# Moving the per-tile FFN jobs inside an attention loop, on one core

## The edit

Only the steps of the jobs move. The jobs of the odd tiles of the wide chunks come one or two steps later, so that down stands in the second step of the following chunk. Tiles 10 to 13 start one step later, and their hqT and down stand among the jobs of the next tile: y, xqT, gate, up at steps 195, 199, 201, 203 for tile 10, then its hqT at 209 between y (207) and xqT (211) of tile 11, and its down at 217 behind up (215) of tile 11. Tile 14's first four jobs come one step later; its hqT and down stay at 254 and 255, and the down of tile 13 now stands at 253. GpSimd's two instructions for each layer norm are put in the new order.

```diff
@@ -86,15 +86,16 @@
                14: ("q", 256), 16: ("u", 1), 18: ("q", 512), 20: ("u", 2), 22: ("q", 1024), 24: ("u", 3),
                26: ("q", 1536), 28: ("w2", 0), 30: ("gate", 0), 32: ("up", 0), 33: ("down", 0)}
 
+
     TAIL = KT - 1
     WIDE, DENSE = KT - 6, KT - 2
     EVEN = {"y": 3, "xqT": 7, "gate": 9, "up": 11, "hqT": 15, "down": 17}
-    ODD = {"y": 18, "xqT": 22, "gate": 24, "up": 26, "hqT": 30, "down": 31}
+    ODD = {"y": 19, "xqT": 23, "gate": 25, "up": 27, "hqT": 31, "down": 33}
     TILE_AT = {t: (BEGIN[t // 2 + 1], ODD if t % 2 else EVEN) for t in range(WIDE)}
     for t in range(WIDE, DENSE):
-        TILE_AT[t] = (BEGIN[WIDE // 2 + 1] + LAG + 12 * (t - WIDE),
-                      {"y": 0, "xqT": 4, "gate": 5, "up": 7, "hqT": 10, "down": 11})
-    TILE_AT[DENSE] = (BEGIN[-2] + LAG, {"y": 0, "xqT": 4, "gate": 6, "up": 8, "hqT": 12, "down": 13})
+        TILE_AT[t] = (BEGIN[WIDE // 2 + 1] + LAG + 1 + 12 * (t - WIDE),
+                      {"y": 0, "xqT": 4, "gate": 6, "up": 8, "hqT": 14, "down": 22})
+    TILE_AT[DENSE] = (BEGIN[-2] + LAG, {"y": 1, "xqT": 5, "gate": 7, "up": 9, "hqT": 12, "down": 13})
     JOB_AT = {at: (kind, i, None) for at, (kind, i) in PREP_AT.items()}
     for t, (base, offsets) in TILE_AT.items():
         JOB_AT |= {base + d: (kind, 0, t) for kind, d in offsets.items()}
@@ -359,9 +360,13 @@
                 pool.tensor_tensor(r.rstd[:, which:which + 1], r.ve[:, :], minus_half[:, :],
                                    ALU.pow).then_inc(rstd_ready, 1)
 
-            for tile in range(TAIL):
-                for which in range(3):
-                    rstd(ROWS[tile % 2], which)
+            for at in sorted(JOB_AT):
+                kind, _, tile = JOB_AT[at]
+                if tile is not None and kind == "y":
+                    rstd(ROWS[tile % 2], 0)
+                    rstd(ROWS[tile % 2], 1)
+                elif tile is not None and kind == "down":
+                    rstd(ROWS[tile % 2], 2)
             for which in range(3):
                 rstd(ROWS[TAIL % 2], which)
```

## The program it belongs to

```python
# attention without softmax: x is (1, 2048, 128), 16 heads of 8
x_proj = jax.nn.silu(x @ W1 + b1)
u, v, q, k = jnp.split(x_proj, 4, axis=-1)
scores = jnp.einsum('bqhd,bkhd->bhqk', qh, kh)
attn = jax.nn.silu(scores) / S
av = jnp.einsum('bhqk,bkhd->bqhd', attn, vh).reshape(B, S, D)
y = _layernorm(av * u, gamma, beta) @ W2 + b2
x = _layernorm(x + y)
# FFN with blockwise fp4 quantisation (blocks of 16) of x, h and the three weights
gate = fp4_linear(x, w_gate)          # 128 -> 352
up = fp4_linear(x, w_up)
h = jax.nn.silu(gate) * up
x = _layernorm(x + fp4_linear(h, w_down))
```

## The kernel as it stood

| | us |
|---|---|
| median of 3 runs | 524.06 (523.19 to 524.69) |
| profiled execution | 523.96 |
| its span | 522.2 |
| PE busy | 502.7 (96%) |
| ScalarE (ACT) busy | 490.9 (94%) |
| VectorE (DVE) busy | 212.3 (41%) |
| GpSimd (POOL) busy | 56.6 (11%) |

### One profiled run, no edit

How to read it: one execution, slowest core, us unless ns; L and a number is a source line. 1 busy time by engine, 2 the same in 40 slices (tenths; PEclk the granted TensorE clock), 3 DMA queues, 4 the chain that set the end, 5 groups by cost and what they waited for, 6 DMA issues and landing times.

```text
span 522.2 us, 20050 instructions
## 1 busy us (share of the span) xinstructions
PE 502.7 (96%) x9054; PEld 265.5 (51%) x9056; DVE 212.3 (41%) x624; ACT 490.9 (94%) x557; POOL 56.6 (11%) x148
## 2 busy tenths in 40 slices
PE   8899999999999999999999999999999999999996
PEld 5454334444444434444443444444477777777753
DVE  5447742332433432243433432243434354544344
ACT  5899999999999999999999999999999999999920
POOL 7700001010010101001010100001010110101010
PEclk9899999999999999999999999999999999999999
DMA  7831450000000000000000000000000000000000
GB/s 186 203 94 48 107 141 4 1 8 3 6 3 1 8 2 8 3 1 8 2 8 1 8 1 8 3 3 8 1 9 4 9 9 5 9 3 9 4 8 6
DMA packets 15155, 12.38 MB, mean 24 GB/s; under 512 B 1783, under 2 KB 14718, under 8 KB 15070
## 3 DMA queue, kind: packets, MB, share of 16 engines
q1 hardware_dynamic: 14088, 9.44, 6.9%
q0 software_dynamic: 688, 1.40, 1.1%
q10 hardware_dynamic: 294, 0.26, 0.2%
HBM read 1.92 MB, written 1.05 MB: 6 GB/s over the span
## 4 chain that ended last, share of the span: by engine, by line
ACT 50%; PE 32%; issue 13%; DVE 2%; POOL 1%; DMA 1%; POOLq 0%; DVEq 0%; ACTq 0%
ACT attn L601 50%; PE ps L371 30%; PE ps L385 2%; DMA q_stack<-parts 1%; POOL rstd_b L359 1%; PE ps L414 0%; DVE stats_b L764 0%; ACT feat L601 0%; POOL ve_b L358 0%; DVE mv_b L766 0%; ACT v_sb L601 0%; DVE x_b L769 0%; DVE x1p_b L774 0%; DVE xn_b L742 0%; DVE xn_b L743 0%
## 5 line engine op out<-in xcount | busy, mean ns | idle before, releaser
L601 ACT ACTIVATE attn<-ps 128x1024 f32<-128x1024 f32 x512 | 478.8, 1191 | 3.4 <-PE ps L371 3.1
L371 PE MATMUL ps<-attn,v_pad 128*32 128x256 f32 (+1 forms) x5120 | 274.5, 341 | 0.4 <-ACT attn L601 0.3
L371 PE MATMUL ps<-q_stack,k_stack 64*128 64x256 bf16 (+1 forms) x2560 | 174.1, 251 | 10.9 <-ACT attn L601 1.4
L371 PEld LDWEIGHTS ps<-attn,v_pad 128*32 128x32 f32 x5120 | 132.4, 109 | 80.4 <-issue 38.9
L371 PEld LDWEIGHTS ps<-q_stack,k_stack 64*128 64x128 bf16 x2560 | 78.5, 94 | 135.1 <-ACT attn L601 90.6
L358 POOL TENSOR_TENSOR ve_a<-mv_a,eps_col 128x1 f32<-128x1 f32 x24 | 4.6, 191 | 264.2 <-DVE mv_a L766 264.2
L814 DVE TENSOR_TENSOR gate_a<-gate_a,ps 128x352 f32<-128x352 f32 x8 | 4.2, 522 | 55.4 <-PE ps L371 55.4
L358 POOL TENSOR_TENSOR ve_b<-mv_b,eps_col 128x1 f32<-128x1 f32 x24 | 4.6, 192 | 175.6 <-DVE mv_b L766 175.6
L814 DVE TENSOR_TENSOR gate_b<-gate_b,ps 128x352 f32<-128x352 f32 x7 | 3.7, 522 | 47.0 <-PE ps L371 47.0
L371 PE MATMUL ps<-zeros 128*128 128x512 bf16 (+1 forms) x63 | 16.1, 403 | 1.3 <-DVE zeros L835 1.2
L701 DVE CAST parts<-feat 128x512 bf16<-128x512 f32 (+1 forms) x10 | 3.7, 373 | 26.8 <-ACT feat L601 26.8
(11 more groups left out here) (152 smaller groups left out, 346.9 us busy)
## 6 DMA issues: line engine op xcount, KB each, us to landing
q_stack<-parts SPq DMA_DIRECT2D x18, 128.0 KB, 2.4
k_stack<-parts SPq DMA_DIRECT2D x15, 128.0 KB, 3.5
x_sb<-in_L_attn_x SPq DMA_DIRECT2D x3, 256.0 KB, 4.6
k_stack<-zeros SPq DMA_DIRECT2D x6, 128.0 KB, 4.8
q_stack<-zeros SPq DMA_DIRECT2D x6, 128.0 KB, 2.9
k_stack<-parts SPq DMA_DIRECT2D x9, 64.0 KB, 2.1
q_stack<-parts SPq DMA_DIRECT2D x9, 64.0 KB, 2.9
out<-x_a SPq DMA_DIRECT2D x8, 64.0 KB, 1.6
```

Source lines behind the costliest of these rows:

```text
L371: return pe.matmul(to, lhsT, rhs, start=start, stop=stop, skip_group_check=True)
L601: return act.activation(to, frm, ACT.Silu, **kw)
```

## Measured

The edit cost 0.64% of the run time.

The changed kernel takes 527.62 us (median of four, 526.93 to 528.21) against 524.05 us. The ratio is 1.0064, with a 95% interval of 1.0043 to 1.0085: slower by 3.6 us. The profiled execution took 526.93 us, its span was 525.1 us, 2.9 us over the 522.2 us of the kernel before, so it shows 2.9 us of the 3.6 us.

What follows compares the result with a forecast made beforehand. The prediction took ScalarE to set the pace where the change acts; 2.1 + 0.7 + 1.0 - 1.28 = 2.5 us longer gave 526.6 us, range 524.5 to 528.4, with chance 0.76 of slower by over 0.3%.

Steps and rivals of the forecast that it cites:

- The bank wait at step 210: Narrow chunks: the product waits for VectorE to copy tile 10's h transposes after tile 11's y job; adds 2.1 us.
- The wait for tile 12's gate at step 226: Narrow chunks: the product waits for tile 12's gate, whose Silu stands behind an activation of step 226; about 0.7 us more.
- The end: Tile 13's output work (2.1 us) precedes tile 14's copy of h, so its down and zu come 1.0 us later than possible.
- The gain at tile 14: Step 242: tile 14's y, one step later, finds zu ready, which removes ScalarE's only narrow-chunk gap, 1.28 us.
- The odd tiles of the wide chunks: Wide chunks: ScalarE has no gap there, so moving the odd tiles gives nothing.
- The strongest way to the other side: TensorE is far enough ahead that bank waits cost ScalarE nothing; only the 1.28 us gain counts, giving 522.8 us.

## Looking back

### Why the prediction was right, and which of its terms were mis-sized

**The main cause.** The change makes the kernel 3.6 us slower (524.05 to 527.62 us) because TensorE's product at step 210, the first of a chunk, needs a PSUM bank that still holds tile 10's transposed h. The change put these transposes at step 209, behind tile 11's y job at step 207. VectorE takes its work in order and copied them only after that job, at 413.92 us, though they were made by 411.4 us; TensorE waited 2.77 us, and ScalarE, which sets the pace, ran dry for 2.13 us. With only VectorE's order altered, so that it copied the transposed h inside the y job, and all of TensorE's steps and banks as they were, that gap was gone and the kernel took 524.61 us against 524.22 us of the kernel before. With only tile 11's y one step earlier the gap was 0.29 us and the time 524.54 against 523.73 us. By the Trainium skill, "PSUM — Partial Sum Buffer", section "Engine vs sequencer instructions", VectorE's queue is strictly first in, first out; the trace agrees with that, by the 2.5 us that the made transposes lay waiting.

**The bank wait at step 210, forecast at 2.1 us.** The first profile of the changed kernel gave 2.13 us. The forecast held because it followed VectorE's whole y job (7.2 us from TensorE's y to xn) and counted how many activations ScalarE had left. What it missed is that the wait has a second price. In a second profile of the same changed kernel the granted clock was 0.50 (1.2 GHz) behind the wait, the 32 products took 1.94 us instead of 1.08, and ScalarE lost 3.40 us at this place. The Trainium skill, "TensorE: Matmul & The Clock Gate", section "HAM oscillation — how this bites in real kernels", tells of matmuls that start at the lower clock after TensorE has waited; two of the three profiles with the 2.77 us wait agree, with 0.50, and the third does not, with 1.00.

**The wait for tile 12's gate at step 226, forecast at 0.7 us.** The product there needs the bank that holds the gate's result until ScalarE's Silu has taken it. The gap was 0.68 us, and another of 0.22 us followed, around the job up of step 227, probably because TensorE had not caught up: 0.90 us. With this gate alone one step earlier, at 224, both were gone. The time does not measure them (526.46 against 524.22 us), for in that profile the clock fell behind the wait at step 210.

**The end, forecast at 1.0 us.** This term was mis-sized. The forecast had tile 13's output work, 2.1 us, ahead of VectorE's copy of tile 14's h, and zu, the input of tile 15's y, 1.0 us later than it could be. The order is there, and the work took 2.15 us (498.42 to 500.57; the forecast had read its 2.1 us from the same work of tile 14). But zu starts 2.15 us behind ScalarE's last activation instead of 1.72: that is 0.43 us. Measured from ScalarE's end, the copy was finished 1.09 us later than before (501.09 us against an end at 501.99, where it had been 497.47 against 499.45). TensorE's down, which reads the copy, had stood 0.72 us behind it at its own step in the kernel before (498.19 us) and now followed after 0.06 us (501.15 us). This slack of 0.66 us, which the term left out, took up the rest.

**The gain at tile 14, 1.28 us.** It was right: this move (tile 14's y, xqT, gate and up one step later) made alone in the kernel before gave 522.84 against 524.22 us. In the changed kernel 0.16 to 0.19 us of it is lost again at the same place, because the product of step 242 waits 0.65 us for tile 12's down of step 241, whose first VectorE operation stands behind the quantisation of tile 13's h.

**The odd tiles of the wide chunks, forecast to give nothing.** That was right: between 60 and 400 us ScalarE is busy for 340 of 340 us in the changed kernel, and the stretch from its 65th to its 341st attention activation is as long as before within 0.1 us.

**The sum.** Forecast were 2.1 + 0.7 + 1.0 - 1.28 = 2.5 us, measured 3.6 us. The table compares what the profiles show with the medians. The visible sum is ScalarE's gaps in the narrow chunks plus the time from its last attention activation to zu, less the same of the kernel before; the measured one is the difference of medians in the same comparison, uncertain by 0.5 to 1.1 us to either side.

| kernel | visible, us | measured, us |
|---|---|---|
| changed, clock 1.00 behind the wait | 2.37 | 3.57 |
| changed, clock 0.50 behind the wait | 3.60 | 3.20 |
| changed, tile 12's gate one step earlier (clock 0.50) | 2.59 | 2.24 |
| changed, tile 10's copy inside the y job | 0.23 | 0.39 |
| changed, tile 11's y one step earlier | 0.51 | 0.81 |
| changed, tile 10's copy inside the y job, tile 12's gate one step and tile 13's down three steps earlier | -0.52 | -0.69 |
| before, tile 14's first four jobs one step later | -1.29 | -1.38 |

The changed kernel's two medians, 3.57 and 3.20 us above the kernel before, lie between its two profiles, 2.37 us at the full clock and 3.60 us at the lower one; the errors of the other terms nearly cancel (2.5 us forecast, 2.37 us visible at the full clock). So the clock, which the forecast left out, is the best account of the missing 1.1 us, with two limits. The two profiled executions took the same 526.93 us: the one at full clock behind the wait had met the lower clock in the preparation, at 17 to 20 us, and started 1.40 us later into the narrow chunks (0.76 us of this came with the lower clock, 0.64 us before it), so the first row of the table lacks this. And half of the executions of the kernel before meet the lower clock somewhere too. The mean granted clock of each execution tells: in profiles with such a stretch before ScalarE's last activation it is 0.997 or below, in those without 0.998 or more. All 11 executions of the changed kernel lie at 0.997 or below, but only 24 of 49 of the kernel before, and the medians of these 24 are 0.5 and 1.2 us, in the two series of runs, above those of the other 25. An estimate from these numbers: 2.37 us visible, plus 0.8 to 1.2 us in every execution, less 0.5 to 1.2 us in half of the ones before, makes 2.6 to 3.3 us, where 3.57 and 3.20 were measured. The rest is within the noise of the medians. That the wait makes the fall more frequent is what these counts show; what it costs apart from the wait was not isolated by a kernel that keeps TensorE busy meanwhile. The strongest way to the other side, that TensorE is far enough ahead to hide the bank waits, did not happen: ScalarE had three activations left when TensorE began to wait, and it stood idle for 2.13 us before the next scores.

### What to carry to other kernels

When side jobs share an accumulator's bank with the main loop, write down for each change of banks which job holds the bank last and what its consumer still has in front of it in its own queue. That queue (here 7.2 us for one layer-norm-and-quantise job), and not the job's own copy (0.6 us), sets the wait. Jobs that are two steps apart on TensorE can still be back to back on VectorE. Of a bundle of moves, time each alone: here the later jobs of one tile gained 1.4 us, and the moves of tiles 10 to 13 lost over twice that in idle time of ScalarE.

### What the runs showed of the hardware

A wait of 2.77 us, of a TensorE that had been busy for 5.90 of 6.00 us before it, was followed by a granted clock of 0.50 in two of three profiles and by 1.00 in the third; waits of 0.93 and 1.51 us were followed by products at full speed (1.08 us for 32). Where it fell, it stayed low for over 2.5 us and ScalarE lost 1.3 us more (3.40 against 2.13 us). The lower clock also came without this wait: in the preparation of the kernel before, from 15.80 to 19.20 us, and in 24 of its 49 executions in the two series, by their mean granted clock. With the wait of 2.77 us it came, by the same means, in 20 of 21 executions. A median over executions of one kernel therefore mixes some with such a stretch and some without.
